# Cross attention's output with tokens on the partitions, in a fused decoder layer

## The edit

The product is turned round: `attended` now makes 8 tiles of 128 positions by 128 channels, each from 4 float32 products with 128 columns, with the transposed queries as weights. So a position's norm lies along the free axis. ScalarE squares each tile with an accumulated row sum; VectorE clamps the 8 sums; GpSimd's power follows as before; ScalarE scales the rows of the first half, VectorE those of the second; TensorE transposes the scaled tiles back; `normed_out` multiplies by the gain and adds the residual. The column-sum products, the spreading of the norms and GpSimd's residual sum are gone. The output bias is halved at the start and added to a block of `gm` by GpSimd (the queries' weights of a position sum to two in that block). The order of the steps in a turn is new on all engines; several steps moved to a neighbouring turn's list.

```diff
-    "bo": sb("x_bo", [P, 1]),
+    "bo": sb("x_bo", [P, P]),      # broadcast over the partitions, times 0.5
 # GpSimd
-            def x2_sum(b):
-                nc.gpsimd.tensor_tensor(x2[:, :], xt[:, :], xr[:, :], ALU.add)
+            def heads_bias(b):
+                pool.wait_ge(S["g_out"], b + 1)
+                nc.gpsimd.tensor_tensor(gm[:, 0, :], gm[:, 0, :], bo[:, :], ALU.add)
 # ScalarE
-                nc.scalar.activation(sq[:, cols], tail[h], ACT.Square, bias=bo[:, 0:1])
-                nc.scalar.activation(osb[:, cols], tail[h], ACT.Identity, bias=bo[:, 0:1])
+            def row_squares(b, h):
+                for s in range(4 * h, 4 * h + 4):
+                    last = nc.scalar.activation(sq[:, s, :], tail[h][:, (s % 4) * P:(s % 4 + 1) * P], ACT.Square,
+                                                accum_out=ssum[:, s:s + 1])
+            def rows_scaled(b, h):          # called for h = 0
+                act.wait_ge(S["r_ready"], b + 1)
+                for s in range(4 * h, 4 * h + 4):
+                    last = nc.scalar.activation(scaled[:, s, :], tail[h][:, (s % 4) * P:(s % 4 + 1) * P], ACT.Copy,
+                                                scale=rnorm[:, s:s + 1])
 # VectorE
-                nc.vector.tensor_scalar(ssq[:, :], tail[0][:, 0:NS], 1e-24, None, ALU.max)
+                nc.vector.tensor_scalar(ssq[:, :], ssum[:, :], 1e-24, None, ALU.max)
+            def rows_scaled(b, h):          # called for h = 1
+                nc.vector.tensor_tensor(scaled[:, 4 * h:4 * h + 4, :], tail[h], rnorm (broadcast), ALU.mult)
-                nc.vector.scalar_tensor_tensor(xt[:, cols], osb[:, cols], gain[:, 0:1], tail[h], ALU.mult, ALU.mult)
+                nc.vector.scalar_tensor_tensor(x2[:, cols], tail[h], gain[:, 0:1], xr[:, cols], ALU.mult, ALU.add)
 # TensorE
-                for q in range(NP):
-                    last = nc.tensor.matmul(tail[h], gm[:, q, :], qet[:, q, h * BANK:(h + 1) * BANK],
-                                            start=(q == 0), stop=(q == NP - 1))
+                for s in range(4 * h, 4 * h + 4):
+                    for q in range(NP):
+                        last = nc.tensor.matmul(tail[h][:, (s % 4) * P:(s % 4 + 1) * P], qet[:, q, s * P:(s + 1) * P], gm[:, q, :],
+                                                start=(q == 0), stop=(q == NP - 1))
-            def squares(b):
-                for s in range(NS):
-                    last = nc.tensor.matmul(tail[0][:, s:s + 1], sq[:, s * P:(s + 1) * P], ones[:, 0:1], start=True, stop=True)
-            def row_norms(b, h):
-                    last = nc.tensor.transpose(tail[h][:, ...], rnorm[:, s:s + 1].to_broadcast([P, P]), id32[:, :])
+            def rows_back(b, h):
+                pe.wait_ge(S[f"row_scaled{h}"], b + 1)
+                    last = nc.tensor.transpose(tail[h][:, (s % 4) * P:(s % 4 + 1) * P], scaled[:, s, :], id32[:, :])
```

More of the change, by code:

```diff
@@ L146, in _ @@
                     sp.dma_start(dst[:, :], d[src]).then_inc(s_const, 16)
-                for dst, src in (("bo", "bo"), ("gain", "g")):
-                    sp.dma_start(shared[dst][:, :], d[src]).then_inc(s_vec, 16)
+                sp.dma_start(shared["bo"][:, :], d["bo"].rearrange("p o -> (p o)").partition_broadcast(P)).then_inc(s_vec, 16)
+                sp.dma_start(shared["gain"][:, :], d["g"]).then_inc(s_vec, 16)
                 for k in range(KC):
@@ L1039, in phase_rest @@
         sw_d = sb("f_sw_d", [P, E])
-        id32, id16, idh, ones, u = (shared[n] for n in "id32 id16 idh ones u".split())
+        id32, id16, idh, u = (shared[n] for n in "id32 id16 idh u".split())
         wk_hi, wk_lo, wq_hi, wq_lo = (shared[n] for n in "wk_hi wk_lo wq_hi wq_lo".split())
@@ L1186, in load_residual @@
             def load_residual(b):
-                if counts(b):
-                    sp.wait_ge(S["x2_ready"], b)
+                if counts(2 * b):
+                    sp.wait_ge(S["x2_ready"], 2 * b)
                 sp.sem_inc(S["passed_sp"], 1)
@@ L1279, in run @@
                     normalise(b, 4)
+                    heads_bias(b)
                     normalise(b, 5)
                     normalise(b, 6)
+                    normalise(b, 7)
+                    norm_pow(b)
+                if f:
+                    output_sum(fb)
             walk(pool, run, ready=lambda: pool.wait_ge(S["ffn_vectors"], 16 * 6))
@@ L1379, in run @@
                     query_out(b, 1)
-                    query_exp(b, 4)
+                    key_out(b, 7)
+                if f:
+                    codes_scaled(fb, 0)
+                if x:
                     query_out(b, 2)
-                    key_out(b, 7)
+                if f:
+                    codes(fb, 0)
                 if k:
@@ L1400, in run @@
                 if x:
+                    heads_out(b)
+                    query_out(b, 3)
                     query_exp(b, 5)
+                if f:
+                    codes_out(fb, 1)
                 if k:
                     key_exp(kb, 3)
-                if f:
-                    codes_scaled(fb, 1)
-                    codes(fb, 1)
                 if x:
+                    query_out(b, 4)
                     query_exp(b, 6)
-                    query_out(b, 4)
+                    query_exp(b, 7)
                 if k:
@@ L1421, in run @@
                 if x:
-                    query_out(b, 6)
+                    row_squares(b, 0)
+                if k:
+                    query_exp(kb, 0)
+                    query_exp(kb, 1)
+                if x:
+                    row_squares(b, 1)
                 if k:
@@ L1599, in squares_take @@
             def squares_take(b):
-                dve.wait_ge(S["ss_full"], b + 1)
+                dve.wait_ge(S["fin_out"], 2 * b + 2)
                 if counts(b):
                     dve.wait_ge(S["r_ready"], b)
-                nc.vector.tensor_scalar(ssq[:, :], tail[0][:, 0:NS], 1e-24, None, ALU.max).then_inc(S["ss_taken"], 1)
+                nc.vector.tensor_scalar(ssq[:, :], ssum[:, :], 1e-24, None, ALU.max).then_inc(S["ss_taken"], 1)
+            def rows_scaled(b, h):
+                dve.wait_ge(S["r_ready"], b + 1)
+                if counts(2 * b):
+                    dve.wait_ge(S["rb_full"], 2 * b)
+                nc.vector.tensor_tensor(scaled[:, 4 * h:4 * h + 4, :], tail[h].rearrange("p (s c) -> p s c", c=P),
+                                        rnorm[:, 4 * h:4 * h + 4].unsqueeze(2).to_broadcast([P, 4, P]), ALU.mult).then_inc(S[f"row_scaled{h}"], 1)
             def down_out(fb, h):
@@ L1613, in normed_out @@
             def normed_out(b, h):
-                if counts(b):
-                    dve.wait_ge(S["x2_ready"], b)
-                dve.wait_ge(S["fin_out"], 2 * b + h + 1)
+                if h == 0:
+                    dve.wait_ge(S["xr_loaded"], 16 * (b + 1))
+                    if counts(b):
+                        dve.wait_ge(S["y_ready"], b)
                 dve.wait_ge(S["rb_full"], 2 * b + h + 1)
                 cols = slice(h * BANK, (h + 1) * BANK)
-                nc.vector.scalar_tensor_tensor(xt[:, cols], osb[:, cols], gain[:, 0:1], tail[h], ALU.mult,
-                                               ALU.mult).then_inc(S["xt_ready"], 1)
+                nc.vector.scalar_tensor_tensor(x2[:, cols], tail[h], gain[:, 0:1], xr[:, cols], ALU.mult,
+                                               ALU.add).then_inc(S["x2_ready"], 1)
             def run(i, l, k, x, f, h):
                 lb, kb, b, fb, hb = i + 2, i + 1, i, i - 1, i - 2
[L1624 to L1631, removed]
                 if x:
                     query_inverse(b, 0)
-                    query_max(b, 3)
+                if h:
+                    down_out(hb, 0)
+                    down_out(hb, 1)
                 if f:
-                    squares_take(fb)
+                    rows_scaled(fb, 1)
                 if x:
                     query_sum(b, 1)
[L1639 to L1645, removed]
                     query_take(b, 2)
+                    query_max(b, 3)
                 if f:
@@ L1663, in run @@
                 if x:
-                    query_sum(b, 3)
+                    query_take(b, 3)
                 if f:
                     ln3_rows(fb)
+                if k:
+                    key_max(kb, 0)
+                    key_bias(kb, 0)
+                if x:
+                    query_sum(b, 2)
+                    query_inverse(b, 2)
+                if f:
+                    input_max(fb, 0)
+                    input_scale(fb, 0)
+                    input_inverse(fb, 0)
                 if x:
                     query_max(b, 4)
-                    query_inverse(b, 3)
-                    query_take(b, 4)
                 if k:
@@ L1673, in run @@
                     key_bias(kb, 1)
+                if x:
+                    query_take(b, 4)
                 if f:
-                    input_max(fb, 0)
-                    input_scale(fb, 0)
```

(133 more changed lines are left out.)

163 lines of the change are left out of this document (32 added, 131 removed).

## The program it belongs to

```python
# q = layernorm(x), k = v = ctx, each (32, 128 channels, 1024 positions)
qh = einsum('bcn,oc->bon', q, Wq)  # and kh, vh likewise; 8 heads of 64
qh = softmax(qh, axis=-2) * SCALE
kh = softmax(kh, axis=-1)
context = einsum('bhdn,bhen->bhde', kh, vh)
out = einsum('bhde,bhdn->bhen', context, qh).reshape(b, 512, -1)
out = einsum('bcn,oc->bon', out, Wo) + bo[None, :, None]
norm = maximum(sqrt(sum(out * out, axis=1, keepdims=True)), 1e-12)
x = x + out / norm * g * sqrt(128)
# then: x = x + ffn(layernorm(x)), int8-like codes, 1024 -> 512 -> 1024
```

## Baseline

| | |
|---|---|
| median of 3 runs | 2706.96 us (2705.89 to 2708.79) |
| the profiled execution's own time | 2705.9 us |
| its span | 2704.1 us |
| TensorE busy | 2543.1 us (94%) |
| VectorE busy | 2109.8 us (78%) |
| ScalarE busy | 1709.3 us (63%) |
| GpSimd busy | 1159.9 us (43%) |
| granted TensorE clock, mean | 0.984 |
| chain that ended last, TensorE's share | 48% of the span |

### Profiler output for the unedited kernel

One profiled execution on the slowest core, in us unless ns is written; L12 is line 12 of the kernel. 1 busy time (PEld: TensorE's weight loads), 2 busy tenths in 40 slices (PEclk: granted clock), 3 DMA queues, 4 the chain that ended last, 5 costly groups with the idle time before them and its releaser, 6 DMA issues.

```text
span 2704.1 us, 52216 instructions
## 1 busy us (share of the span) xinstructions
PE 2543.1 (94%) x15856; PEld 1440.3 (53%) x15856; DVE 2109.8 (78%) x4261; ACT 1709.3 (63%) x4247; POOL 1159.9 (43%) x907
## 2 busy tenths in 40 slices
PE   0899999999999999986899999999999999999995
PEld 0455555555555555542455556555555555555552
DVE  6877777777777777762688888888888888888884
ACT  2655666665556666652676776767667676776763
POOL 0334444444444444441235444453544445344452
PEclk9999999999999999997999999999999999999997
DMA  4222222222222222221411111111111111111110
GB/s 189 63 87 78 85 82 81 93 93 93 93 84 79 90 74 91 93 71 55 175 48 47 47 55 54 47 47 47 47 50 59 47 47 47 47 47 56 53 40 16
DMA packets 54254, 188.78 MB, mean 70 GB/s; under 512 B 6336, under 2 KB 7616, under 8 KB 54208
## 3 DMA queue, kind: packets, MB, share of 16 engines
q1 hardware_dynamic: 54208, 188.21, 20.1%
HBM read 121.05 MB, written 67.14 MB: 70 GB/s over the span
## 4 chain that ended last, share of the span: by engine, by line
PE 48%; ACT 2%; issue 1%; DVE 1%; POOL 1%; DMA 0%; POOLq 0%; SPq 0%; DVEq 0%; ACTq 0%
PE bk L1849 8%; PE ba L1811 8%; PE bt L1801 4%; PE bt L1790 4%; PE bk L1767 2%; PE bu L1832 2%; PE bk L1769 2%; PE bk L1768 2%; PE bk L1856 2%; PE bq L1753 2%; PE bq L1754 2%; PE bq L1755 2%; PE ba L1832 2%; ACT codet L1329 1%; PE ba L1838 1%
## 5 line engine op out<-in xcount | busy, mean ns | idle before, releaser
L1226 POOL TENSOR_TENSOR qe<-qe,qinv 128x512 f32<-128x512 f32 x256 | 282.9, 1110 | 693.1 <-DVE qinv L1490 693.1
L514 ACT ACTIVATE prob<-prob,negmax 128x128 f32<-128x128 f32 x1024 | 396.1, 390 | 230.6 <-DVE negmax L635 230.4
L462 POOL TENSOR_TENSOR prob<-prob,rsum 128x512 f32<-128x512 f32 x256 | 318.1, 1262 | 501.9 <-DVE rsum L639 501.9
L1300 ACT COPY kext<-bt 128x512 f32<-128x512 f32 x256 | 149.4, 583 | 250.8 <-PE ba L1811 137.5
L522 ACT COPY probt<-scores 128x512 f32<-128x512 f32 x256 | 147.5, 591 | 184.7 <-PE scores L929 184.6
L1811 PE MATMUL ba<-kext,cxt 128*128 128x512 f32 x512 | 251.6, 593 | 1.6 <-ACT kext L1300 1.6
L1496 DVE TENSOR_REDUCE kneg<-bk 128x1 f32<-128x1024 f32 x128 | 156.7, 1224 | 104.3 <-PE bk L1769 103.9
L1849 PE MATMUL bk<-qet,gm 128*128 128x512 f32 x512 | 230.4, 593 | 2.1 <-issue 1.4
L1305 ACT ACTIVATE qe<-qe,x_scale_q 128x512 f32<-128x512 f32 x256 | 186.3, 728 | 42.7 <-DVE qe L1479 42.7
L1486 DVE TENSOR_REDUCE qsum<-qe 128x8 f32<-128x512 f32 x256 | 173.9, 679 | 41.6 <-ACT qe L1305 41.6
L857 PE MATMUL acc<-wqkv_hi,xnt_hi 128*128 128x512 f16 x512 | 195.7, 382 | 1.2 <-DVE xnt_lo L698 1.2
(11 more groups left out here) (209 smaller groups left out, 6345.0 us busy)
## 6 DMA issues: line engine op xcount, KB each, us to landing
cx_dram<-cx_out SPq DMA_DIRECT2D x32, 513.0 KB, 6.5
cx_all<-cx_dram SPq DMA_DIRECT2D x32, 513.0 KB, 3.5
xa<-x SPq DMA_DIRECT2D x32, 512.0 KB, 3.9
cx_in<-ctx SPq DMA_DIRECT2D x32, 512.0 KB, 4.5
xres<-x SPq DMA_DIRECT2D x32, 512.0 KB, 4.6
x_dram<-x SPq DMA_DIRECT2D x32, 512.0 KB, 2.9
xn_dram<-xn_all SPq DMA_DIRECT2D x32, 512.0 KB, 2.9
x_xn<-xn_dram SPq DMA_DIRECT2D x32, 512.0 KB, 4.5
```

The source lines that it names most:

```text
L462: nc.gpsimd.tensor_tensor(prob[:, k], prob[:, k], rsum[:, k].unsqueeze(2).to_broadcast([P, NG, P]), ALU.mult).then_inc(s_norm, 1)
L514: last = nc.scalar.activation(prob[:, k, g, :], prob[:, k, g, :], ACT.Exp, bias=negmax[:, k, g:g + 1], accum_out=psums[:, k, g:g + 1])
L1226: nc.gpsimd.tensor_tensor(e, e, qinv[:, r, :].unsqueeze(2).to_broadcast([P, XH, XD]), ALU.mult).then_inc(S["q_norm"], 1)
```

## Measured

Run time went down by 0.94%.

The changed kernel takes 2680.14 us, the median of 4 runs (2678.51 to 2681.62), against 2706.43 us before (the runs of the table above and one more): 26.3 us less, a ratio of 0.9906 with a 95% interval of 0.9894 to 0.9919. The profiled execution took 2678.79 us, its span is 2676.9 us.

A forecast was written before the change was run, and what follows sets the result against it. The prediction took TensorE, busy 42.77 of 43 us, to bound the kernel: 2707 us before, minus 51 gained on TensorE, plus 13 for latency, about 2669; it predicted 2668 us, 2642 to 2698 in 8 of 10 cases.

The forecast's parts named there:

- TensorE's gain: On TensorE, column sums removed minus the turned product's charge: 1.76 - 0.18 = 1.58 us a batch, 51 us in all.
- the turned product: Output product on TensorE: 32 records a half at 0.11 us, 3.52 us instead of 3.43; 0.18 us more a batch.
- all of it counts because TensorE bounds the kernel: TensorE, busy 42.77 of 43 us: what leaves its queue counts 32 times, if no new wait takes its place.
- the reordering: New order of steps: the forecast left little for it beside the 13 us charged for latency.
- The wait that was charged: TensorE between last product and first transpose back: chain 5.4 us or more, about 5.0 other work; 0.4 us a batch, 13 us.
- ScalarE's squares: Four squares on ScalarE in the chain from last product to first transpose back, put at 1.9 us.
- ScalarE's list: ScalarE's added squares, accumulator reads and four scalings: about 5 us for 2.8 removed; it has the room.

## Looking back

### Why the time fell by 26 us and not by 39

The forecast was 2668 us (its sum gives 2669), 2642 to 2698; 2680.1 was measured, against 2706.4 before. It was faster, as forecast, by two thirds of the 39 us that were expected.

**TensorE's gain was sized well.** The forecast took 1.76 us for the column sums and charged 0.18 for the turned product, because the load of weights would hide behind 128 columns. It does nearly: 32 records in 3.57 us a half, 0.112 each, so the charge is 0.28 us and the gain 1.48 us a batch, 47 us in all.

**The step that failed is that all of it counts because TensorE bounds the kernel, and that little has to be left for the reordering.** Of 1.48 us a turn 0.74 arrived: a turn was 42.79 us and is 42.05. With TensorE's list 0.28 us shorter still (the changed kernel with its output product back at 512 columns) the turn stayed at 42.05 us, and TensorE waited 0.27 us longer for VectorE. TensorE's list alone no longer set the turn. Before the change it did for the most part: with seven of eight column sums left out of the old kernel 1.54 us left TensorE and the turn fell by 0.99. The forecast looked for what the new order might cost only in the chain of the norm, and not in what GpSimd and VectorE do to each other.

**The main cause of what was measured:** the column sums left TensorE's list, which gives up to 1.48 us a turn, and three instructions of VectorE that the change did not touch became slower, which took about half of it back. VectorE's list grew from 36.5 to 39.0 us a turn. Of these 2.5 us, 0.69 is the scaling of the second half. 1.7 are the three, which the new order placed behind a running instruction of GpSimd: the rows of the third norm took 1.52 us instead of 0.81, the two products of the gate 0.97 and 1.42 instead of 0.69 each. With GpSimd's normalising of the three query tiles beside them cut to one head of eight, the three were short again, the turn was 41.36 us and the kernel took 2658.0 us, 22 us less. So 1.43 of the 1.48 us a turn arrived there, with VectorE's scaling still in its list. With as much cut from GpSimd at other tiles, they stayed slow and it took 2678.2 us. That the neighbourhood costs about 22 us is therefore shown. What TensorE waits for says how it gets there: 0.37 us behind the second half of the product for VectorE's codes (the feed-forward part's input to its last product), to which VectorE came from the gate's products without an idle stretch over 0.04 us, 0.28 right behind that at the end of TensorE's own turn (0.15 with the neighbours gone), and 0.20 at a key projection for ScalarE's exponentials, whose maximum stands on VectorE right behind the slow rows of the norm.

That VectorE's list with its short trips to ScalarE, GpSimd and TensorE is what now closes the turn fits these runs, but beyond that one stretch the loop was not followed link by link. Nor was it tried whether an order exists that keeps all the work and has no such neighbours. Only one wait was: it made the norm's rows short, delayed GpSimd's next product by 0.30 us, and cost 7 us.

**The wait that was charged did not come.** The forecast put 0.4 us a batch on the chain from the last product over squares, clamp, power and scaling to the first transpose back, 5.4 us against 5.0 us of other work. The first transpose back started at 1717.18, the moment TensorE's work before it was over. ScalarE's squares, here four of them with their reads of the accumulator in the changed kernel, were quicker than the 1.9 us of the forecast:

```profile
1711.64 0.28 ACT L1362 ACTIVATE sq<-bk 128x128 f32<-128x128 f32 x1
1711.82 0.19 ACT L1362 ACTIVATION_READ_ACCUMULATOR sq<-bk 128x1 f32 x1
1711.91 0.27 ACT L1362 ACTIVATE sq<-bk 128x128 f32<-128x128 f32 x1
...
1712.41 0.29 ACT L1362 ACTIVATE sq<-bk 128x128 f32<-128x128 f32 x1
1712.57 0.22 ACT L1362 ACTIVATION_READ_ACCUMULATOR sq<-bk 128x1 f32 x1
```

They took 1.15 us (1711.64 to 1712.79), a tile each 0.26 us. But VectorE came to the clamp only at 1713.86, behind a maximum that waited for TensorE, and the whole chain took 5.74 us (1711.44 to 1717.18). It was covered, in part by gaps that TensorE had for other reasons (0.37 and 0.28 us). With GpSimd's work cut at the three tiles these gaps were nearly gone, the chain took 5.28 us, and again the transposes did not wait for it: so the 0.4 us was charged for a wait that is not there in either kernel. ScalarE's list grew by 0.8 us a turn, where the forecast had about 2.2.

**The reordering was not a side matter.** The same steps in the old order took 2746.0 us, 39 us more than before the change. Three steps there stand without cover: the key projection behind VectorE's gain and residual, which waits for GpSimd's output sum; the last product behind the codes; the transposes back behind ScalarE's scaling. The new order is worth 66 us to these steps, though it brought the bad neighbours with it.

### What to carry to other kernels

An engine that is 99% busy bounds a pipelined turn only until it is relieved: before counting a removal times the number of turns, look at the next engine's busy time and add what the change gives to it. Busy time alone does not tell the price: here VectorE's 0.69 us of added work was borne, and the 1.7 us of slowed instructions were not. Compare the durations of the instructions that a change did not touch; one that grew points to a neighbour on another engine, and cutting the neighbour's work gave the time back here, while the one attempt to do it by placement cost more than it brought. Work that is taken from the bounding engine may have covered a trip between two others: look at what stood behind it in the list.

### What the runs showed of the hardware

VectorE and GpSimd can hold each other up. A VectorE instruction from SBUF to SBUF that began 0.07 us behind a GpSimd product of 1.04 us took 1.52 us instead of 0.81 and ended 0.55 us after it. It also goes the other way. Here are GpSimd's and VectorE's timelines in the kernel before, where both began at once:

```profile
1711.30 1.59 POOL L1226 TENSOR_TENSOR qe<-qe,qinv 128x512 f32<-128x512 f32 x1 [1.64 <-DVE qinv L1490]
1711.30 0.69 DVE L1556 SCALAR_TENSOR_TENSOR sig<-sig,gate 128x512 f32<-128x512 f32 x1
```

GpSimd's took 1.59 us instead of 1.04, and VectorE's its usual 0.69. The Trainium skill, page "SBUF — State Buffer", section "SBUF: two separate sides", says that the two engines share one pair of ports as an exclusive lock: whichever starts first has it for its whole instruction, and on VectorE both its two-port modes and, against a GpSimd operation that reads SBUF, operations with two inputs in SBUF ask for it. Both traces agree as far as they go: the gate's products have two input tensors in SBUF, and each of the three slow instructions ended 0.55 or 0.56 us after GpSimd's. The rows of the norm have one input tensor, so for them it would have to be a two-port mode, which no run here shows by itself.

A float32 weight load of 128x128 and 128 float32 columns overlap almost fully: 0.112 us for both together, where the loads alone went at 0.110 in the column sums and the columns alone, by a quarter of a 512-column record, would take 0.107.

On ScalarE the read of the accumulator overlaps the next instruction: records of 0.28 and 0.19 us follow each other every 0.26 us, so their sum (0.47) overstates a row sum's price.
